# A four-layer graph network on one core: split and aggregation passes in one stage, blocks opened together, degrees read by block

## The edit

The separate stages for the splits go. `stage_aggregate` now takes a list of passes and does the split in a prelude (`Split`): one call runs the first split and the three GCN passes, another the norm split and the GIN pass. The first three blocks of a first pass are opened at once, that is, their sums advance together group by group as `parts` is written; the first two blocks of a following pass are opened before the last blocks of the pass before are finished. The sums use five PSUM banks instead of three, the identity is added three blocks ahead instead of one, the weights of the next pass are split during the present one, and the weights of later projections are loaded from the GpSimd queue. The degrees are read by block, after each block's store.

```diff
             @block.sync  (stage_edges)
-                sp.wait_ge(s_stored, 1)
-                with nc.allow_non_contiguous_dma(reason="one column"):
-                    sp.dma_start(k.deg[:], k.e_dram[:, :, D].rearrange("b p -> p b")).then_inc(s_deg, 16)
-                sp.wait_ge(s_deg, 16)
...
                 def body(b, side):     (GpSimd)
                     pool.wait_ge(s_store, b * 48 + 48)
                     pool.sem_inc(s_free, 1)
+                    with nc.allow_non_contiguous_dma(reason="one column"):
+                        pool.dma_start(col(k.deg, b), rows[:, D:D + 1]).then_inc(s_deg, 16)
                     pool.wait_ge(s_masks, b + 2)
                     pool.sem_inc(s_seen, 1)
                     pool.dma_start(dram(k.m_dram, b), m_out[:]).then_inc(s_mstore, 16)
...
-                pool.sem_inc(s_stored, 1)
+                pool.wait_ge(s_deg, 16 * NB)
...
+    def dve_group(self, dve, k, parts, n):     (class Split)
+        if n < NG:
+            if self.normalise:
+                for b in range(n * GB, (n + 1) * GB):
+                    norm_block(dve, k, blk(k.xs, b), b)
+                dve.drain().then_inc(self.s_given, 1)
+            else:
...
+                dve.tensor_tensor(self.scratch[n % 2], groups_of(k.xs)[n], scale, ALU.mult).then_inc(self.s_given, 1)
+        if n >= 1:
...
+            dve.scalar_tensor_tensor(out[:, :, D:2 * D], out[:, :, 0:D], -LO, self.scratch[(n - 1) % 2],
+                                     ALU.mult, ALU.add).then_inc(self.s_lo, GB)
...
+    TAIL_A, TAIL_B, TAIL_C = 18, 21, 24     (stage_aggregate)
...
             @block.tensor
+                def sums(n, s, i, first, end):
+                    parts = passes[n][0]
+                    if first == 0:
+                        pe.wait_ge(s_loop[n], s + 1)
+                    for c in range(first, end):
+                        mm = pe.matmul(k.ps[0:P, bank_of(i), :], a_ring[0:P, i, c * P:(c + 1) * P], parts[:, c, :],
+                                       start=(c == 0), stop=(c == NB - 1), skip_group_check=True)
+                    if end == NB:
+                        mm.then_inc(s_agg[n], 1)
...
+                def opening(n, together):
+                    given = prelude.s_lo if n == 0 else s_parts[n - 1]
+                    def piece_of(first, end):
+                        pe.wait_ge(given, end)
+                        for s in range(together):
+                            sums(n, s, s, first, end)
+                    if n == 0:
+                        for m in range(NG):
+                            piece_of(m * GB, (m + 1) * GB)
+                    else:
+                        piece_of(0, TAIL_A)
+                        turn(n - 1, NB - 1, GB - 1)
+                        weigh(n - 1, NB - 2, GB - 2)
+                        piece_of(TAIL_A, TAIL_B)
+                        weigh(n - 1, NB - 1, GB - 1)
+                        piece_of(TAIL_B, TAIL_C)
+                        piece_of(TAIL_C, NB)
+
+                for n in range(len(passes)):
+                    together = at_once if n == 0 else ahead
+                    opening(n, together)
+                    pe.wait_ge(owns[n].s_split, 1)
+                    for s in range(together, GB):
+                        sums(n, s, s, 0, NB)
+                        for u in range(1 if s == together else s, s + 1):
+                            turn(n, u - 1, u - 1)
+                            if u >= 2:
+                                weigh(n, u - 2, u - 2)
+                    with pe.Fori(1, NG) as it:
+                        for i in range(GB):
+                            sums(n, it * GB + i, i, 0, NB)
+                            turn(n, it * GB + (i - 1), (i - 1) % GB)
+                            weigh(n, it * GB + (i - 2), (i - 2) % GB)
...
             @block.vector
-                        if s + 1 < NB:
-                            loops(s + 1, (i + 1) % GB, (s + 1) // GB)
+                        loops(n, s + 3)
...
+                prelude.dve_first(dve, k)
+                for m in range(NG + 1):
+                    prelude.dve_group(dve, k, passes[0][0], m)
+                    if m == 1:
+                        loops(0, 0)
+                        loops(0, 1)
+                        loops(0, 2)
+                owns[0].split(dve)
...
+                for n in range(len(passes)):
+                    for s in range(NB + 2):
+                        step(n, s, s % GB)
...
+                        if s == 3 and n + 1 < len(passes):
+                            owns[n + 1].split(dve)
+                        if n == 1 and s == GB - 1:
+                            for projection in then:
+                                projection.fold(dve)
...
-            stage_first_split(nc, k, ring, pa, owns)
-            stage_aggregate(nc, k, "g1", ring, False, pa, "gcn", owns[0], out_parts=pb)
-            stage_aggregate(nc, k, "g2", ring, False, pb, "gcn", owns[1], out_parts=pa, then=[p1, p3, p4])
-            stage_aggregate(nc, k, "g3", ring, True, pa, "last", owns[2])
+            stage_aggregate(nc, k, "gcn", ring, [(pa, "gcn", pb), (pb, "gcn", pa), (pa, "last", None)], 3, 2, owns,
+                            then=[p1, p3, p4])
...
-            stage_norm_split(nc, k, "p2", ring, pa, own)
-            stage_aggregate(nc, k, "gi", ring, True, pa, "gin", own, mw=mw)
+            stage_aggregate(nc, k, "gi", ring, [(pa, "gin", None)], 3, 2, [own], mw=mw)
```

More of the change, by code:

```diff
@@ L247, in stage_edges @@
         s_used = [sem("e_used0"), sem("e_used1")]
-        s_seen, s_stored = sem("e_seen"), sem("e_stored")
+        s_seen = sem("e_seen")
         s_x = sem("e_x")
@@ L591, in groups_of @@
     return [tile[:, g * GB:(g + 1) * GB] for g in range(NG)]
[L594 to L632, removed]
 def blk(t, b):
@@ L762, in __init__, with norm_factors @@
         self.s_hi, self.s_lo, self.s_cols = sem("mw_hi"), sem("mw_lo"), sem("mw_cols")
-def stage_aggregate(nc, k, name, ring, last_pass, parts, finish, own, out_parts=None, mw=None, then=()):
-    gin = finish == "gin"
+def norm_factors(dve, k, s_var, s_root):
+    for b in range(NB):
+        dve.bn_aggr(k.mv[:, b, :], k.stats[:, b, :])
+    dve.drain()
+    dve.tensor_scalar(k.rstd[:], k.mv[:, :, 1], LN_EPS, None, ALU.add).then_inc(s_var, 1)
+    dve.tensor_copy(k.mean[:], k.mv[:, :, 0])
+    dve.wait_ge(s_root, 1)
+    dve.reciprocal(k.rstd[:], k.rstd[:])
+    dve.drain()
@@ new lines, in norm_block, with bank_of, __init__, act @@
+def norm_block(dve, k, out, b):
+    return dve.tensor_scalar(out, blk(k.xs, b), col(k.mean, b), col(k.rstd, b), ALU.subtract, ALU.mult)
+def bank_of(i):
+    return i
+class Split:
+    def __init__(self, nc, ctx, name, normalise, scratch):
+        sem = sem_of(nc, ctx)
+        self.normalise, self.scratch = normalise, scratch
+        self.s_root, self.s_given, self.s_hi, self.s_g, self.s_lo, self.s_ready = (
+            sem(f"{name}_{v}") for v in ("root", "given", "hi", "g", "lo", "ready"))
+    def act(self, act, k, parts):
+        act.wait_ge(self.s_ready, 1)
+        root = k.rstd if self.normalise else k.dinv
+        act.activation(root[:], root[:] if self.normalise else k.deg1[:], ACT.Sqrt).then_inc(self.s_root, 1)
+        for n, out in enumerate(groups_of(parts)):
+            act.wait_ge(self.s_given, n + 1)
+            if not self.normalise:
+                act.mul(out[:, :, 0:D], self.scratch[n % 2], 1.0 / LO).then_inc(self.s_hi, 1)
+                continue
+            x = groups_of(k.xs)[n]
+            act.copy(out[:, :, 0:D], x).then_inc(self.s_hi, 1)
+            if n >= 2:
+                act.wait_ge(self.s_lo, (n - 1) * GB)
+            act.mul(self.scratch[n % 2], x, LO).then_inc(self.s_g, 1)
+    def dve_first(self, dve, k):
+        if self.normalise:
+            for b in range(NB):
+                dve.bn_aggr(k.mv[:, b, :], k.stats[:, b, :])
+            dve.drain()
+            dve.tensor_scalar(k.rstd[:], k.mv[:, :, 1], LN_EPS, None, ALU.add).then_inc(self.s_ready, 1)
+            dve.tensor_copy(k.mean[:], k.mv[:, :, 0])
+            dve.wait_ge(self.s_root, 1)
+            dve.reciprocal(k.rstd[:], k.rstd[:])
+        else:
+            dve.tensor_scalar(k.deg1[:], k.deg[:], 1.0, None, ALU.add).then_inc(self.s_ready, 1)
+            dve.wait_ge(self.s_root, 1)
+            dve.reciprocal(k.dinv[:], k.dinv[:])
+            dve.drain()
+            dve.tensor_scalar(k.dinv_lo[:], k.dinv[:], LO, None, ALU.mult)
+        dve.drain()
+    def dve_group(self, dve, k, parts, n):
+        if n < NG:
+            if self.normalise:
+                for b in range(n * GB, (n + 1) * GB):
+                    norm_block(dve, k, blk(k.xs, b), b)
+                dve.drain().then_inc(self.s_given, 1)
+            else:
+                scale = k.dinv_lo[:, n * GB:(n + 1) * GB].unsqueeze(2).to_broadcast([P, GB, D])
+                if n >= 2:
+                    dve.wait_ge(self.s_lo, (n - 1) * GB)
```

(225 more changed lines are left out.)

69 lines of the change are left out of this document (6 added, 63 removed).

## What the kernel has to compute

```python
# layer 0: GCN, three times (ReLU after the first two); loops added to the edges
deg  = segment_sum(ones, col)
norm = rsqrt(deg)[row] * rsqrt(deg)[col]
h    = h @ W.T
out  = segment_sum(h[row] * norm[:, None], col) + b
# layer 2: GIN, up to its MLP
e   = relu(edge_attr @ ee_w1 + ee_b1) @ ee_w2 + ee_b2
agg = segment_sum(x[src] + e, dst)          # loops added, with edge_attr 0
h   = (1 + eps) * x + agg
```

## The kernel as it stood

| what | value |
|---|---|
| time, median of 3 | 3223.88 us (3221.93 to 3223.89) |
| profiled execution: time / span | 3220.0 us / 3218.4 us |
| TensorE (PE) busy | 2781.8 us, 86% |
| VectorE (DVE) busy | 2426.8 us, 75% |
| ScalarE (ACT) busy | 1469.0 us, 46% |
| PE busy in 790 to 945 us (first pass) | 153.81 of 155 us, granted clock 1.00 |
| PE busy in 957 to 1117 us (second pass) | 151.09 of 160 us, granted clock 0.97 |
| PE busy in 1127 to 1290 us (third pass) | 158.10 of 163 us, granted clock 0.96 |
| PE busy in 1722 to 1874 us (pass of layer 2) | 152.00 of 152 us, granted clock 1.00 |

### Profiler output for the unedited kernel

How to read it: one execution, slowest core, us unless ns; L and a number is a source line. 1 busy time by engine, 2 the same in 40 slices (tenths; PEclk the granted TensorE clock), 3 DMA queues, 4 the chain that set the end, 5 groups by cost and what they waited for, 6 DMA issues and landing times. The chain is left out here.

```text
span 3218.4 us, 53024 instructions
## 1 busy us (share of the span) xinstructions
PE 2781.8 (86%) x14072; PEld 1927.0 (60%) x14073; DVE 2426.8 (75%) x5690; ACT 1469.0 (46%) x2939; POOL 79.7 (2%) x118
## 2 busy tenths in 40 slices
PE   4999999984988999598996979999967989878894
PEld 2544444442665666477784646767645777667673
DVE  5899999995555545789976757777758888588984
ACT  1455555552111111365553235666645566355552
POOL 0000010110000000000000000000000000000000
PEclk9999999997999999899998989999988999989997
DMA  2122333444343332433205521000033331333311
GB/s 70 50 91 91 112 122 120 132 143 148 130 122 120 130 109 90 160 110 120 89 22 173 188 51 20 0 0 0 0 110 111 120 110 51 130 111 110 100 50 40
DMA packets 196006, 302.13 MB, mean 94 GB/s; under 512 B 32997, under 2 KB 173332, under 8 KB 195892
## 3 DMA queue, kind: packets, MB, share of 16 engines
q1 hardware_dynamic: 184164, 254.31, 25.4%
q0 software_dynamic: 11728, 46.45, 4.0%
HBM read 252.71 MB, written 47.98 MB: 93 GB/s over the span
## 5 line engine op out<-in xcount | busy, mean ns | idle before, releaser
L1458 PE MATMUL ps<-h_att,t_p 125*125 125x257 f32 x3750 | 863.6, 389 | 91.6 <-DVE t_p L1412 61.4
L1458 PEld LDWEIGHTS ps<-h_att,t_p 125*125 125x125 f32 x3750 | 705.5, 191 | 242.1 <-DVE t_p L1412 101.1
L1316 ACT ACTIVATE t_e<-t_rrow,q 125x625 f32<-125x625 f32 x375 | 303.6, 810 | 282.3 <-DVE t_p L1412 279.2
L1412 DVE SCALAR_TENSOR_TENSOR t_p<-t_e,m_counts 125x625 f32<-125x625 f32 x375 | 298.9, 804 | 33.5 <-PE ps L1458 22.3
L845 PE MATMUL ps<-parts_a,a_ring 125*125 125x512 f16 x1250 | 282.0, 383 | 42.5 <-DVE a_ring L918 42.5
L1401 DVE TENSOR_TENSOR t_e<-t_e 125x1250 f32<-125x1250 f32 (+1 forms) x195 | 273.8, 1404 | 59.5 <-ACT t_e L1318 58.1
L1318 ACT ACTIVATE t_e<-t_rrow,q_slope 125x625 f32<-125x625 f32 x375 | 300.3, 801 | 0.0
L487 ACT ACTIVATE r_e<-ps 125x512 f32<-125x512 f32 x254 | 152.2, 599 | 323.7 <-PE ps L530 323.7
L425 DVE TENSOR_SCALAR marks<-t_iota,begin,key 125x1050 f16<-125x1050 uint16 x508 | 279.6, 550 | 0.1
L541 PE MATMUL ps<-marks,low_hot 125*128 125x504 f16 x1524 | 272.6, 313 | 0.0
L547 PE MATMUL ps<-r_e,dst_hot 125*42 125x257 f32 x1016 | 272.4, 390 | 0.0
(11 more groups left out here) (268 smaller groups left out, 4247.7 us busy)
## 6 DMA issues: line engine op xcount, KB each, us to landing
a_ring<-a_dram SPq DMA_DIRECT2D x100, 781.2 KB, 4.3
m_masks<-m_dram SPq DMA_DIRECT2D x75, 781.2 KB, 5.9
m_counts<-a_dram SPq DMA_DIRECT2D x75, 781.2 KB, 4.5
ea<-in_eaT SPq DMA_DIRECT2D x255, 125.0 KB, 2.1
a_dram<-a_out POOLq DMA_DIRECT2D x25, 781.2 KB, 3.9
m_dram<-m_out POOLq DMA_DIRECT2D x25, 781.2 KB, 3.9
gi_staged<-in_L_gnn_w SPq DMA_DIRECT2D x10, 512.0 KB, 5.9
xs<-in_x POOLq DMA_DIRECT2D x1, 3125.0 KB, 35.1
```

What stands on the lines that cost most here:

```text
L1316: act.activation(e[:, m, 0, c % 2, :], rrow[:, 0].rearrange("p j n -> p (j n)"), ACT.Exp, bias=k.q[:, c:c + 1])
L1412: dve.scalar_tensor_tensor(p[:, p_slot(g, c)], e[:, m, 0, c % 2, :].rearrange("p (j n) -> p j n", j=GB), 1.0, chunk(counts, c), ALU.min, A ...
L1458: mm = pe.matmul(k.ps[0:P, j, 0:D + 1], p[:, p_slot(g, c), j, :], k.h[:, c, :], start=(c == 0), stop=(c == NB - 1))
```

## Expected

TensorE was taken to set the end, with its stretches of standing still between stages to be won. Terms 7.5 + 7 + 9.5 + 11 + 4 = 39 us off 3223.9 gave 3185 us, range 3168 to 3203.

## Timing with the edit

Change in run time: -0.59%.

The changed kernel takes 3204.84 us (median of 5 runs, 3199.6 to 3206.22) beside 3223.26 us for the kernel before on the same chip. The ratio is 0.9941 with a 95% interval of 0.9926 to 0.9955: 18 us faster, 0.6%. The profiled execution has a span of 3202.8 us, 15.6 us less than the one of the kernel before.

A forecast was written before the change was run, and what follows sets the result against it.

The forecast's parts named there:

- the two pass borders: Between passes: opening two blocks fills about 7 us and keeps the clock up; 5.5 us for each border, 11 together.
- layer 2: Norm split: products may start 14 us earlier, less 4.5 us for the queue of finished blocks; net 9.5 us.
- the degrees: Before the next stage: reading degrees block by block behind each store takes 7.5 of 8.7 us.
- the first split: First split: three blocks opened group by group start 11 us earlier, less 4 us of stall; net 7 us.
- the folds: Second pass: three folds hold up VectorE; adding the diagonal three blocks ahead gets TensorE one block further, 4 us.
- 4 us of stall: First split: three blocks end together and queue for transpose, scaling and weights on ScalarE and VectorE; 4 us charged.
- the queue of three finished blocks: Norm split: the same queue on ScalarE and VectorE, longer here, costs 4.5 us.
- The rival named in the forecast: Openings stay at half clock: 250 products cost about 0.21 us more each, 52 us, ending near 3237 us; slower 0.04.

## Review

### Why the prediction was right and wrong

The forecast was 3185 us, 39 us faster; the kernel took 3204.84 us, 18 us faster, about half the gain. The direction was right. What gain there is comes from the two pass borders (18.4 us in the profiled executions, 11 forecast) and from layer 2 (5.2, 9.5 forecast). The forecast's 7.5 us for the degrees turned into a loss of 4.3, its 7 us for the first split into a loss of 0.5, its 4 us for the folds into 1.4, and another 4.6 us went in two stretches for which it had no term; there the cause is open. Together that is the 15.6 us by which the profiled executions differ.

**The main cause of the missing gain: a border's drain, not the read, held the stage.** The forecast took the 8.7 us from the issue of the one read of all degrees, at the end of the stage that builds the edge counts, to the next stage's start for the read's time, and expected 7.5 of them back. At that border GpSimd also drains its transfer queue, beside the read. With the drain left out of the kernel before, the next stage began 5.8 us after the read's issue in place of 8.7, and the time moved by only 0.1% (interval -0.2% to 0): the drain had been the later of the two. So reading earlier could bring nothing by itself. With the reads by block the distance from the last mask store's issue to the next stage even grew from 12.8 to 14.7 us, and the tail of the stage before the border by 2.3, together 4.27 us; with these reads undone alone the distance fell back to 13.1 us. With the drain left out of the changed kernel it is 4.6 us and the kernel 9.7 us faster. The step that failed is the wait: the forecast put the whole stretch down to the read, where two things ended near each other and the later one was the drain. The reads by block do save time once the drain is gone: without it, the distance was 9.8 us with the one read and 4.6 with the reads by block. Whether the 2 us by which they lengthen the border with its drain are a longer drain, after 25 more transfers, was not tried by itself.

**The first split's opening was paid back by loads that were moved beside it.** Forecast: products 11 us earlier, 4 us of stall, net 7. The products did start 6.9 us after the stage's start in place of 18.3. But the change also moved twelve loads of later weights, 1.66 MB, to the stage's beginning, on GpSimd's queue, while five blocks of the count matrix, of 781 KB each, are being fetched. VectorE could take up the third of these blocks only 13.3 us after the stage's start; it stood 5.76 us for it, and the splits of the later groups with it. The fifth finished sum, behind which the blocks follow at one pace, came 50.0 us after the stage's start, 49.5 before: nothing won. With those loads held back until the first sum it came after 42.5 us: a gain of 7.0, the forecast's net, and the stall was then 4.5 us. The step that failed is one that was missing: the forecast's sum has no term for the moved loads. The Trainium skill, "DMA: Bandwidth & Descriptors", section "Issuing engines are not separate DMA queues", says that transfers started by different engines run on the same 16 DMA engines and interleave. The trace agrees: the transfer engines were 97% busy while the third block was awaited, and the count blocks' median time to landing fell from 12.4 to 8.1 us once GpSimd's loads were moved.

**Layer 2's opening: right mechanism, a cost too small.** Forecast: products 14 us earlier, 4.5 us for the queue of three finished blocks, net 9.5; measured net 5.2. The 14 us came (9.2 us after the stage's start in place of 23.2). The term that was too small is the queue, which cost about 9: after the fourth sum three transposes and two weight products took 9.3 us on TensorE, 5.9 us of it waits that the profile puts down to VectorE, and the granted clock fell from 1.00 to 0.50, so that the next sum took 6.70 us in place of 5.56. With two blocks opened in place of three the same place took 2.3 us, and the fifth sum came 5.6 us earlier after the stage's start.

**The pass borders: right, and too careful.** Forecast 5.5 us each, measured 8.65 and 9.74. The forecast saw about 7 us of standing in a window of 10 us; from the last sum of one pass to the fifth of the next the border cost 11.2 us over the pace of 6.27 us a block, and costs 2.6 now. The waits for the last chunks came to 0.28 and 0.66 us, and the clock, which had been at 1.2 GHz in the second half of the border, stayed at 2.4 GHz.

**The folds: gained and given back.** The folds are work of VectorE on the weights of later projections, in the middle of the second pass. Forecast 4 us, measured 1.4. With the identity added three blocks ahead TensorE did get one block further: the seventh sum of the second pass was 5.3 us earlier relative to the sixth. But its next transpose needs a block that VectorE scales after the folds, and the eighth sum came 10.2 us after the seventh, where 6.3 is the pace. TensorE stood 6.54 us in place of 8.91, and the sum behind that wait ran in part at the half clock in both kernels (7.54 and 7.60 us, where 5.56 is usual). The folds took VectorE 10.4 us in both.

Without the drain and with the loads later the kernel takes 3184.12 us. That this is the forecast's figure is in part chance: leaving out the drain was no part of the forecast, the openings of layer 2 and the folds stay below their terms, and the borders above theirs. The rival named in the forecast, openings that stay at the half clock and end near 3237 us, was seen in pieces: from 779 to 789 us in layer 0, where the count block was missing, and behind the queues of three blocks (0.50 from 1720 to 1725 us). At the pass borders the clock stayed up.

### What to carry to other kernels

Where a wait is to be taken away, look for a second thing that ends at the same place: here taking away one of the two brought 3 us or nothing, and both 8 (12.8 us to 4.6). An empty stretch in which no byte moves and no engine works, as the 10 us here, points at the border itself. Loads that are moved ahead share the transfer engines with those that start the stage: hold them until the first results are out, unless they are needed sooner. Opening several blocks together fills a border, but they also end together; the time that the next engines need for so many blocks in a row decides how many.

### What was not expected of the hardware

At this border GpSimd's drain cost about 10 us: 14.74 us from the last store's issue to the next stage with it and 4.63 without, in the same kernel, though the stores had landed and were waited for by semaphore. In the kernel before it took 2.9 us longer than a read of 3125 single words (5.8 us).
